# The front part of the next batch in halves of 512 tokens, one PSUM bank each

## The chip, the cores and the metric

The kernel runs on one core of a Trainium2 chip. The metric is the device time of one execution in microseconds (us). Its engines are named as in the profile: PE (TensorE matmul), PEld (its weight loads), DVE (VectorE), ACT (ScalarE), POOL (GpSimd), SP (SyncE, which issues the DMAs).

## What is computed

Eight batches of 1024 tokens with 128 channels go through two residual blocks. In short:

```
xn = layernorm(x)
s  = rwkv(xn)          # token shift, k/v/r products, a scan over tokens in log space, channel mix relu(h@Wck)^2@Wcv
g  = silu(coupling(xn))# 3 cycles: c = sigmoid(mlp4(xn)); xn = xn + f(c) * twist(xn);  mlp4: 128 -> 128 -> 64 -> 32 -> 1, gelu
x  = x + s * g
xn = layernorm(x)
s  = softmax((cos tq . cos tk + sin tq . sin tk) / sqrt(128)) @ V @ Wo   # tq = Q * inv_wave + phase, all 1024 tokens
g  = silu(two layers of windowed attention (8 heads of 64, windows of 64) with a gated gelu MLP, on xn)
x  = x + s * g
```

## The kernel before, in words

Work of one batch falls into a *front part* (`block0`: first layer norm, recurrence, coupling cycles, channel mix, second and third norm, phases and their sines) and the rest: `similarities` (the 16 tiles of cos/sin products and their exponentials), `middle_part` (attention times values), two `layer_part`s and `finish`. The front part is a long dependent chain over whole tiles of 128 channels by 1024 tokens. It has PSUM banks 6 and 7 for itself; the rest uses 0 to 5.

Each engine has one program, run in order, and engines meet through semaphores (`Signal`: `x.at(b, n)` is the value after the n-th raise in turn b). The front part of batch b+1 is threaded between the pieces of batch b: on each engine `block0` is a Python generator, and the code of the other parts calls `next(aside, None)` at fixed places. All engines count the same places: 8 in `middle_part`, then for each of the two layers 40 in the token loop (`for n in range(SLOTS)`, ten values of n with four places each) and 10 in the tail, 108 in all. So the first layer's loop holds places 8 to 47 and its tail 48 to 57, the second layer's 58 to 97 and 98 to 107. A piece of the front part at place k stands in every engine's queue between the same pieces of the layer. There is no planner; the number of bare `yield`s sets the places by hand.

In the token loop, for each n, PE does: the projection of q and k of tile n; first place; the transposes of q and k of tile n-1 (`turn_qk`), the mask, v of tile n, the scores of n-1; second place; the transposes of the weights of n-2 (`turn_p`); third place; weights times values of n-2; fourth place. ACT does: two squares; first place; evictions of q, k and v; second place; the norms (ReLU, Ln, Exp) and two evictions of turned weights; third place; the eviction of the output and the exp of the scores; fourth place. DVE does its three pieces (sums of weights and squares, rotation) before the first two places, and the maximum and the subtraction of the scores before the last two. POOL scales the weights, and after its second place adds and scales the rotated q and k.

In the front part before, a product of 1024 tokens is `two` (L343 to L348: two matmuls of 512 columns into banks 6 and 7), eight transposes are `turn8` (L350 to L354), and each eviction by ACT or DVE takes both banks with one instruction (`both(6)`). So a bank pair is written, then read, then written again. PE has its cycles (L400 to L430) from place 31 on, ten places a cycle; the second norm at 61, the channel mix at 69 to 79, output and phases from 84 on. ACT's table sets matter: Ln and Exp share one, Exp and Tanh another, Gelu and Tanh a third, sines have their own. `tables(ACT.Ln)` (L698 to L701) places a load by hand ahead of a wait; every other load stands right before the activation that needs it (L706).

Of DVE, `moments` (L1029 to L1038) and `normalise` (L1040 to L1043) work over all eight tiles of 128 tokens. The recurrence is L1088 to L1137: three scans, each over 1024 tokens, and element-wise work between them. The cycle's are L1145 to L1151, the reduction of the phases L1205 to L1218. POOL's only front work are the four squarings of the channel mix (L1374).

The first batch's front part runs before the loop (`for _ in block0(0)`), with only the building of the rotary tables between its pieces; the last batch has no front part beside it.

Of the kernel before, what the change touches and what calls it, by code (L numbers as in the profile page):

```python
# [22 lines left out]
ACT = mybir.ActivationFunctionType  # L23
# [69 lines left out]
def build(nc, x_d, front_d, vec_d, layer_d, mlp_d, lvec_d, const_d, table_d, mask_d, out_d):  # L93
    ctx = ExitStack()
    with ctx:
# [78 lines left out]
        mean_c = sb("mean_c", [P, 1])  # L174
        g1 = sb("g1", [P, 1])
# [47 lines left out]
        def sig(name, per=1, raised=0):  # L223
# [14 lines left out]
        xn_ps, hn_ps = sig("xn_ps"), sig("hn_ps")  # L238
        xn_c, h_c = sig("xn_c"), sig("h_c")
        hpad0 = sig("hpad0")  # L240
        mix_a, mixed = sig("mix_a"), sig("mixed")
        k_ps, v_ps, r_ps, k_sb, v_sb = sig("k_ps"), sig("v_ps"), sig("r_ps"), sig("k_sb"), sig("v_sb")
        wkv = sig("wkv_step", 15)
        wkv_exp, wkv_ln, wkv_exp2, wkv_gate, r_sb = (
            sig("wkv_exp", 2), sig("wkv_ln"), sig("wkv_exp2", 2), sig("wkv_gate"), sig("r_sb"))
        x1_ps, ln2_stats, ln2_mv, ln2_log, ln2_rstd = (
            sig("x1_ps"), sig("ln2_stats"), sig("ln2_mv"), sig("ln2_log"), sig("ln2_rstd"))
        h2_t, h2_ps, h2_c = sig("h2_t"), sig("h2_ps"), sig("h2_c")
        mix2 = sig("mix2", 3)
        kc_ps, kc_relu, kc_sq = sig("kc_ps", 4), sig("kc_relu", 4), sig("kc_sq", 4)  # L250
        rc_ps, vv_ps, rc_sb, s_mul, s_done = sig("rc_ps"), sig("vv_ps"), sig("rc_sb"), sig("s_mul"), sig("s_done")

        mean_done, gc_ps, gc_sb, gc_c0 = sig("mean_done"), sig("gc_ps", 3), sig("gc_sb", 3), sig("gc_c0")
        cn_ps, cn_sb = sig("cn_ps", 5 * CYCLES), sig("cn_sb", 4 * CYCLES)
        cycle = sig("cycle", 3 * CYCLES)
        gate0, prod0, prod0_ps, x_new = sig("gate0"), sig("prod0", 2), sig("prod0_ps"), sig("x_new")
        y_in, x_mid_done = sig("y_in"), sig("x_mid_done")
        ln3_stats, ln3_mv, ln3_log, ln3_rstd = sig("ln3_stats"), sig("ln3_mv"), sig("ln3_log"), sig("ln3_rstd")
        y_t, y_ps, y_c = sig("y_t"), sig("y_ps"), sig("y_c")
        qk_ps, theta, reduce_s, reduced = sig("qk_ps", 2), sig("theta", 2), sig("reduce_s", 10), sig("reduced", 2)  # L260
        va_ps, va_sb, abs_s, trig = sig("va_ps"), sig("va_sb"), sig("abs_s", 2), sig("trig", 4)
# [3 lines left out]
        gate1, prod1, prod1_ps, out_done = sig("gate1"), sig("prod1", 2), sig("prod1_ps"), sig("out_done", raised=1)  # L265

# [74 lines left out]
        def _(pe):  # L341
# [15 lines left out]

            def block0(b):

                for _ in range(6):  # L360
                    yield
                pe.wait_ge(hn_t.sem, hn_t.at(b, 1))
                turn8(6, lambda i: hn_tt[:, i, :]).then_inc(hn_ps.sem, 1)
                yield
                yield
                pe.wait_ge(h_c.sem, h_c.at(b, 1))
                turn8(6, lambda i: xn_tt[:, i, :]).then_inc(xn_ps.sem, 1)
                yield
                yield
                yield  # L370

                pe.wait_ge(mixed.sem, mixed.at(b, 1))
                pe.wait_ge(xn_c.sem, xn_c.at(b, 1))
                two(6, w("wk"), z_c[:, :]).then_inc(k_ps.sem, 1)
                yield
                yield
                pe.wait_ge(k_sb.sem, k_sb.at(b, 1))
                two(6, w("wv"), z_c[:, :]).then_inc(v_ps.sem, 1)
                yield
                yield  # L380
                pe.wait_ge(v_sb.sem, v_sb.at(b, 1))
                two(6, w("wr"), z_c[:, :]).then_inc(r_ps.sem, 1)
                yield
                yield

                pe.wait_ge(r_sb.sem, r_sb.at(b, 1))
                pe.wait_ge(mean_done.sem, mean_done.at(b, 1))
# [1135 lines left out]
```

## Time and profile before

| | us |
|---|---|
| median of 3 runs (lowest, highest) | 3514.89 (3514.47, 3515.64) |
| the profiled execution, its own time | 3517.12 |
| its span, first to last instruction | 3515.3 |
| PE busy, share of the span | 2503.3, 71% |
| DVE | 1911.5, 54% |
| ACT | 1629.3, 46% |
| POOL | 955.4, 27% |
| mean granted clock of TensorE | 0.866 |

Busy time is the time in which an engine executes; register, branch, semaphore and DMA-issuing instructions don't count. Matmuls are pipelined, so a busy PE is not PE at its peak. The granted clock is a share of full speed: 1.0 is 2.4 GHz, 0.5 is 1.2 GHz. `x N` is a number of instructions. An engine's idle time is put down to the engine that released it last.

### The profile page before, as it was taken

Reading aid. Unit: us, or ns where it says so; the run is one execution under the profiler, and the core shown is the slowest. Engines: PE = TensorE matmul, PEld = TensorE weight load, DVE = VectorE, ACT = ScalarE, POOL = GpSimd, SP = SyncE. Lnnn points to the kernel's source line nnn. Section 1 sums busy time; section 2 is a strip of 40 time slices with the busy share of each in tenths; the row PEclk is TensorE's granted clock in tenths of the full one; section 3 lists DMA queues with packets and bytes.
Section 4 is the critical chain, followed back from the end, with each engine's and each line's share of the span. In section 5 each row is a group of like instructions: output and inputs, shape, how many; then the busy total and the mean of one; then the engine's idle time right before and its main releaser. Section 6 shows DMA issues by size and latency. Waiting matters only on the chain.

```text
span 3515.3 us, 41272 instructions
## 1 busy us (share of the span) xinstructions
PE 2503.3 (71%) x15792; PEld 1412.6 (40%) x15792; DVE 1911.5 (54%) x2931; ACT 1629.3 (46%) x2507; POOL 955.4 (27%) x420
## 2 busy tenths in 40 slices
PE   3576776867768667776777767787677866778776
PEld 2243334433434434343344433444334433344433
DVE  4237456374564646556464565636556374563654
ACT  3236544364443744446344463445534365443543
POOL 0004142041411414124140332403324042330532
PEclk7688988988889888898888888898888988889898
DMA  1000000100001000010000001000010000000010
GB/s 54 0 28 18 21 19 5 37 16 23 17 4 38 17 25 16 2 40 15 26 16 29 15 12 28 15 31 15 9 30 12 31 18 18 22 8 28 20 34 14
DMA packets 47143, 72.48 MB, mean 21 GB/s; under 512 B 6224, under 2 KB 22992, under 8 KB 46672
## 3 DMA queue, kind: packets, MB, share of 16 engines
q1 hardware_dynamic: 46928, 69.57, 7.5%
q8 instruction: 140, 2.29, 0.3%
q14 instruction: 75, 0.61, 0.1%
HBM read 33.90 MB, written 4.19 MB: 11 GB/s over the span
## 4 chain that ended last, share of the span: by engine, by line
PE 48%; DVE 21%; ACT 15%; issue 12%; POOL 3%; SPq 0%; DMA 0%; DVEq 0%; POOLq 0%; ACTq 0%
PE ps L347 7%; PE ps L507 6%; ACT big L706 5%; PE ps L650 5%; PE ps L623 4%; PE ps L353 3%; PE ps L546 3%; PE ps L519 3%; ACT L706 3%; PE ps L608 3%; PE ps L656 2%; PE ps L547 2%; PE ps L591 2%; PE ps L569 2%; DVE big L1270 2%
## 5 line engine op out<-in xcount | busy, mean ns | idle before, releaser
L706 ACT ACTIVATE big<-ps 128x512 f32<-128x512 f32 x896 | 498.6, 596 | 691.8 <-PE ps L546 282.8
L1392 POOL TENSOR_TENSOR work<-work,big 128x1024 f32<-128x1024 f32 x128 | 346.2, 2705 | 1613.8 <-DVE big L1270 1594.5
L1388 POOL TENSOR_TENSOR work<-work,rden 128x1024 f32<-128x1024 f32 x128 | 248.9, 1945 | 648.5 <-DVE rden L1292 648.5
L1275 DVE TENSOR_REDUCE ssq<-big 128x16 f32<-128x1024 f32 x128 | 154.8, 1210 | 324.2 <-ACT big L706 324.2
L1396 POOL TENSOR_TENSOR work<-work,rn 128x1024 f32<-128x1024 f32 x128 | 299.5, 2339 | 61.6 <-ACT rn L706 54.7
L608 PE MATMUL ps<-layer_w,h_s 128*128 128x512 f32 x256 | 165.8, 734 | 172.1 <-ACT big L706 170.2
L1290 DVE TENSOR_REDUCE den<-work 128x8 f32<-128x1024 f32 x128 | 155.5, 1215 | 235.2 <-ACT work L706 234.5
L591 PE MATMUL ps<-big,v_shift 128*64 128x64 f32 x2048 | 168.9, 242 | 99.1 <-ACT big L706 99.1
L1283 DVE TENSOR_REDUCE top_s<-ps 128x8 f32<-128x1024 f32 x128 | 155.4, 1214 | 127.5 <-PE ps L569 127.5
L347 PE MATMUL ps<-z_c,front_w 128*128 128x512 f32 x256 | 156.7, 743 | 87.3 <-DVE z_c L1078 47.0
L591 PEld LDWEIGHTS ps<-big,v_shift 128*64 128x64 f32 x2048 | 153.0, 155 | 133.3 <-issue 133.3
L546 PE MATMUL ps<-layer_w,h_s 128*128 128x512 f32 x256 | 173.4, 766 | 27.1 <-ACT s_att L706 10.5
L650 PE MATMUL ps<-big,mlp_w 128*128 128x512 f32 (+1 forms) x384 | 181.5, 622 | 0.0
L706 ACT ACT_TABLE_LOAD x136 | 174.5, 1283 | 2.4
L569 PEld LDWEIGHTS ps<-big 64*64 64x64 f32 x4096 | 137.4, 158 | 92.0 <-issue 92.0
L706 ACT ACTIVATE ff<-ps 128x512 f32<-128x512 f32 x128 | 76.0, 593 | 209.2 <-PE ps L591 209.2
L569 PE MATMUL ps<-big 64*64 64x128 f32 x4096 | 172.6, 317 | 0.0
L347 PE MATMUL ps<-xn,front_w 128*128 128x512 f32 x160 | 109.2, 820 | 88.4 <-DVE xn L1137 56.0
L706 ACT ACTIVATE work<-work 128x1024 f32<-128x1024 f32 x128 | 134.8, 1053 | 78.1 <-DVE work L1285 77.9
L581 PE MATMUL ps<-const,work 128*128 128x128 f32 x1024 | 155.2, 300 | 21.1 <-POOL work L1388 21.1
L591 PE MATMUL ps<-big,v_win 128*64 128x64 f32 x2048 | 164.1, 244 | 0.0
L1270 DVE TENSOR_TENSOR big<-ps,rotary_tables 128x512 f32<-128x512 f32 x256 | 163.5, 680 | 0.0
(214 smaller groups left out, 4908.9 us busy)
## 6 DMA issues: line engine op xcount, KB each, us to landing
v_shift<-v_win SPq DMA_DIRECT2D x240, 128.0 KB, 2.3
mlp_w<-in_mlps SPq DMA_DIRECT2D x16, 533.0 KB, 5.1
layer_w<-in_layers SPq DMA_DIRECT2D x32, 256.0 KB, 3.5
layer_w<-in_layers SPq DMA_DIRECT2D x16, 512.0 KB, 5.4
x_in<-in_x SPq DMA_DIRECT2D x8, 512.0 KB, 4.7
out<-work SPq DMA_DIRECT2D x8, 512.0 KB, 3.7
big<-in_table SPq DMA_DIRECT2D x1, 2048.0 KB, 10.0
front_w<-in_front SPq DMA_DIRECT2D x1, 1408.0 KB, 5.7
```

The source lines that it names most:

```text
L347: last = mm(ps[0:rows, bank + c, :], lhsT, rhs[:, c * HALF:(c + 1) * HALF], start=start, stop=stop)
L507: last = mm(ps[:, (n + 2) % 4, :], kf[:, kt * P:(kt + 1) * P], qf[:, c * HALF:(c + 1) * HALF], start=(f == 0), stop=(f == 1))
L546: mm(ps[:, 0, :], cols, wq, start=True, stop=True).then_inc(qk_tile.sem, 1)
L569: last = mm(ps[u * DH:(u + 1) * DH, bank, hp * P:(hp + 1) * P], q_rot[rows, hp, u * DH:(u + 1) * DH], k_rot[rows, hp, i * P + u * DH:i * P ...
L591: last = mm(ps[e * DH:(e + 1) * DH, 2, hp * P + u * DH:hp * P + (u + 1) * DH], v_win[:, i, 2 * hp + e, :] if u else v_shift[:, shift_slot( ...
L608: mm(ps[:, 5, :], h_s[:, n * P:(n + 1) * P], wv, start=True, stop=True).then_inc(v_ps2.sem, 1)
L650: last = mm(ps[0:n, 2 * (u % 3) + k, :], w1[:, o:o + n], ln_c[:, c * HALF:(c + 1) * HALF], start=True, stop=True)
L706: return nc.scalar.activation(out, in_, func, **more)
L1270: last = tt(sin_part[:, :, :, lo:hi], by_head(both(0))[:, :, :, half - lo:DH - lo], by_kind(2, i, lo, hi), ALU.mult)
L1388: add(p, p, each(rden[:, i % 2, :], P), ALU.mult).then_inc(p_norm.sem, 1)
L1392: add(rot[:, i % 2, :], rot[:, i % 2, :], rot_sin, ALU.add).then_inc(rot_sum.sem, 1)
L1396: add(r, r, each(rn[:, i % 2, :], DH), ALU.mult).then_inc(rot_done.sem, 1)
```

## The change

All of `block0` on PE, ACT, DVE and POOL is written by halves c = 0, 1 of 512 tokens. Half c has bank 6+c. Each step of half 0 stands at a place k, that of half 1 at k+1, and the next step of half 0 at k+2 (or at k+1 on the next engine). Signals are counted per half, and where both halves would raise the same one out of order there is one for each (`wkv`, `cycle`, `reduce_s`). `two` becomes `product`, one matmul of 512 columns; `turn8` becomes `turn4`; evictions take one bank. The scans of half 1 start from the last column of half 0. In the coupling network's second and third step each half uses both parts of its own bank with 256 columns. The mean over tokens is summed by halves and then added. The squarings on POOL are eight of 512. Several steps of DVE that had a place each now share one: the cycles begin at place 25 (`CYCLE_0`), the second norm at 55 (`SECOND`), the output at 78 (`OUT0`); the last piece is at place 95. Three points still wait for both halves: the first product of the global net (for `r` of both halves and the mean), the recurrence's use of `r`, and the wrap of the last token before the channel mix.

```
+        CYCLE_0, SECOND, OUT0 = 25, 25 + 10 * CYCLES, 48 + 10 * CYCLES
+        class Place:
+            def until(self, n):
+                while self.now < n:
+                    self.now += 1
+                    yield
 # PE
-                    two(6, w("cn1"), xn[:, :]).then_inc(cn_ps.sem, 1)
-                    yield
-                    yield
-                    pe.wait_ge(cn_sb.sem, cn_sb.at(b, 4 * cy + 1))
-                    for c in range(2):
-                        last = mm(ps[c * 64:(c + 1) * 64, 6, :], w("cn2"), k_c[:, c * HALF:(c + 1) * HALF], start=True, stop=True)
+                    at = CYCLE_0 + 10 * cy
+                    for c in range(2):
+                        yield from place.until(at + c)
...
+                        product(w("cn1"), xn, c).then_inc(cn_ps.sem, 1)
+                    for c in range(2):
+                        yield from place.until(at + 2 + c)
+                        pe.wait_ge(cn_sb.sem, cn_sb.at(b, 8 * cy + c + 1))
+                        for q in range(2):
+                            lo = c * HALF + q * 256
+                            last = mm(ps[q * 64:(q + 1) * 64, 6 + c, 0:256], w("cn2"), k_c[:, lo:lo + 256], start=True, stop=True)
+                        last.then_inc(cn_ps.sem, 1)
...
 # ACT
+                for c in range(2):
+                    yield from place.until(14 + c)
+                    act.wait_ge(v_ps.sem, v_ps.at(b, c + 1))
+                    fn(v_c[:, cols(c)], ps[:, 6 + c, :], ACT.Copy).then_inc(v_sb.sem, 1)
+                    act.wait_ge(wkv[c].sem, wkv[c].at(b, 3))
+                    fn(e_a[:, cols(c)], e_a[:, cols(c)], ACT.Exp).then_inc(wkv_exp.sem, 1)
+                    fn(e_b[:, cols(c)], e_b[:, cols(c)], ACT.Exp).then_inc(wkv_exp.sem, 1)
...
-                    fn(halves(k_c[:, :]), both(6), ACT.Gelu, bias=v("cn_b1")).then_inc(cn_sb.sem, 1)
+                    for c in range(2):
+                        yield from place.until(at + 1 + c)
+                        act.wait_ge(cn_ps.sem, cn_ps.at(b, 10 * cy + c + 1))
+                        fn(k_c[:, cols(c)], ps[:, 6 + c, :], ACT.Gelu, bias=v("cn_b1")).then_inc(cn_sb.sem, 1)
...
+                        yield from place.until(OUT0 + 14 + 2 * n + c)
+                        act.wait_ge(reduced.sem, reduced.at(b, 2 * n + c + 1))
+                        fn(co[:, cols(c)], r[:, cols(c)], ACT.Abs).then_inc(abs_s.sem, 1)
 # DVE
-                scan(top[:, 1:T + 1], k_c[:, :], k_c[:, :], 0.0, ALU.max, ALU.max).then_inc(wkv.sem, 1)
-                yield
-                dve.wait_ge(wkv.sem, wkv.at(b, 1))
-                tt(e_a[:, :], top[:, 0:T], top[:, 1:T + 1], ALU.subtract).then_inc(wkv.sem, 1)
-                yield
-                tt(e_b[:, :], k_c[:, :], top[:, 1:T + 1], ALU.subtract).then_inc(wkv.sem, 1)
+                for c in range(2):
+                    yield from place.until(13 + c)
+                    step = wkv[c]
+                    dve.wait_ge(k_sb.sem, k_sb.at(b, c + 1))
+                    if c:
+                        dve.wait_ge(wkv[0].sem, wkv[0].at(b, 1))
+                    scan(top[:, cols(c, 1)], k_c[:, cols(c)], k_c[:, cols(c)], top[:, HALF:HALF + 1] if c else 0.0, ALU.max, ALU.max).then_inc(step.sem, 1)
+                    dve.wait_ge(step.sem, step.at(b, 1))
+                    tt(e_a[:, cols(c)], top[:, cols(c)], top[:, cols(c, 1)], ALU.subtract).then_inc(step.sem, 1)
+                    tt(e_b[:, cols(c)], k_c[:, cols(c)], top[:, cols(c, 1)], ALU.subtract).then_inc(step.sem, 1)
...
 # POOL
-                    add(relus[j][:, 0:T], relus[j][:, 0:T], relus[j][:, 0:T], ALU.mult).then_inc(kc_sq.sem, 1)
-                    yield
-                    yield
+                    for c in range(2):
+                        yield from place.until(SECOND + 11 + 2 * j + c)
+                        pool.wait_ge(kc_relu.sem, kc_relu.at(b, 2 * j + c + 1))
+                        half = relus[j][:, cols(c)]
+                        add(half, half, half, ALU.mult).then_inc(kc_sq.sem, 1)
```

## Rows read from the trace of the kernel before

**Rows 1.** Windows: window, its length, busy time per engine, clock, DMA; whole phases.
```profile
18.80:193.50 174.70, 89.79 (x274) 41.99 (x274) 76.05 (x148) 56.65 (x67) 7.57 (x4) 0.70 0.00 0
193.50:227.00 33.50, 30.59 (x66) 13.52 (x67) 0.22 (x1) 12.97 (x19) 0.00 (x0) 0.87 0.20 64
1490.00:1922.00 432.00, 314.00 (x1981) 177.19 (x1980) 239.92 (x362) 206.83 (x317) 121.45 (x52) 0.88 0.08 20
3218.00:3515.00 297.00, 220.70 (x1705) 129.70 (x1703) 151.77 (x223) 125.85 (x227) 98.39 (x48) 0.88 0.09 22
```
Columns after the length: PE, PEld, DVE, ACT, POOL (with numbers of instructions), granted clock, DMA share, GB/s.

**Rows 2.** Windows, stretches of one turn and of the last batch.
```profile
1537.60:1643.90 106.30, 70.05 (x539) 39.68 (x537) 79.52 (x75) 66.37 (x103) 50.43 (x19) 0.84 0.08 18
1643.90:1722.50 78.60, 58.50 (x335) 29.14 (x335) 31.99 (x58) 36.71 (x51) 9.94 (x5) 0.91 0.07 23
1722.50:1832.00 109.50, 78.46 (x565) 45.19 (x565) 70.00 (x106) 50.50 (x89) 50.43 (x24) 0.84 0.08 17
1770.20:1783.10 12.90, 11.07 (x99) 6.38 (x97) 7.45 (x9) 8.07 (x15) 9.22 (x5) 1.00 0.10 22
3246.50:3309.40 62.90, 50.62 (x502) 29.45 (x501) 46.93 (x53) 39.21 (x78) 39.25 (x19) 0.95 0.14 30
3309.40:3380.20 70.80, 49.33 (x272) 26.91 (x271) 25.11 (x52) 20.94 (x34) 9.94 (x5) 0.78 0.08 25
```

**Rows 3.** Windows, stretches of the prologue, from the recurrence to the sines.
```profile
38.70:66.50 27.80, 5.26 (x14) 2.39 (x14) 20.45 (x16) 16.50 (x17) 0.00 (x0) 0.68 0.00 0
66.50:118.10 51.60, 32.25 (x85) 10.67 (x85) 9.77 (x9) 11.45 (x13) 0.00 (x0) 0.67 0.00 0
118.10:131.30 13.20, 3.90 (x17) 3.10 (x17) 7.15 (x28) 1.72 (x3) 0.00 (x0) 0.50 0.00 0
131.30:151.90 20.60, 15.03 (x21) 4.89 (x21) 0.00 (x0) 6.47 (x7) 7.57 (x4) 0.69 0.00 1
151.90:175.60 23.70, 11.07 (x33) 6.10 (x33) 10.54 (x30) 3.69 (x5) 0.00 (x0) 0.70 0.00 0
175.60:196.40 20.80, 9.59 (x24) 4.20 (x25) 12.71 (x14) 10.91 (x11) 0.00 (x0) 0.66 0.06 19
```

**Rows 4.** Groups of ACT instructions in a turn (1490 to 1922 us).
```profile
L706 ACT ACTIVATE big<-ps 128x512 f32<-128x512 f32 x115 | 64.1, 595 | 93.1 <-PE ps L546 39.7 <-PE ps L581 23.9 <-PE ps L507 19.7
L706 ACT ACT_TABLE_LOAD x18 | 23.1, 1283 | 0.3
L706 ACT ACTIVATE work<-work 128x1024 f32<-128x1024 f32 x16 | 16.9, 1053 | 11.0 <-DVE work L1285 11.0
L701 ACT ACT_TABLE_LOAD x11 | 14.1, 1283 | 0.2
...
L706 ACT ACTIVATE aa<-ps,vec_four 128x256 f32<-128x256 f32 x3 | 1.4, 466 | 0.0
```

**Rows 5.** Groups of DVE and POOL instructions in the same turn.
```profile
L1270 DVE TENSOR_TENSOR big<-ps,rotary_tables 128x512 f32<-128x512 f32 x32 | 20.4, 680 | 0.0
...
L1107 DVE TENSOR_TENSOR z_c<-k_c,top 128x1024 f32<-128x1024 f32 x1 | 3.3, 3253 | 0.0
...
L1123 DVE TENSOR_TENSOR e_a<-v_c,aa 128x1024 f32<-128x1024 f32 x1 | 1.2, 1216 | 0.0
...
L1388 POOL TENSOR_TENSOR work<-work,rden 128x1024 f32<-128x1024 f32 x16 | 31.2, 1952 | 87.1 <-DVE rden L1292 87.1
```

**Rows 6.** Timeline of ACT: start, duration, instruction, from an exp to the next activation.
```profile
1568.77 1.05 ACT L706 ACTIVATE e_b<-e_b 128x1024 f32<-128x1024 f32 x1
1569.83 1.28 ACT L701 ACT_TABLE_LOAD   x1
1571.13 0.65 ACT L706 ACTIVATE ssq<-ssq,floor 128x16 f32<-128x16 f32 x2
```

**Rows 7.** The chain at 1778 us, and a wait between 1530 and 1644 us.
```profile
1778.75 1.91 PE ps L347 x4
...
PE ps L347 <- DVE z_c L1078: 6.5, 1, 6.5
```

More of the change, by code:

```diff
@@ L248, in build @@
[L248 to L255, printed above, removed]
@@ L379, in block0, with product @@
[L379 to L386, printed above, removed]
+                place = Place()
+                def product(lhsT, rhs, c):
+                    return mm(ps[:, 6 + c, :], lhsT, rhs[:, cols(c)], start=True, stop=True)
+                for c in range(2):
+                    yield from place.until(6 + c)
+                    pe.wait_ge(hn_t.sem, hn_t.at(b, 1))
+                    turn4(c, lambda i: hn_tt[:, i, :]).then_inc(hn_ps.sem, 1)
@@ new lines, in block0 @@
+                for c in range(2):
+                    yield from place.until(OUT0 + 10 + c)
+                    pe.wait_ge(theta.sem, theta.at(b, c + 1))
+                    product(w("ak"), xn1, c).then_inc(qk_ps.sem, 1)
+                for c in range(2):
+                    yield from place.until(OUT0 + 12 + c)
+                    pe.wait_ge(theta.sem, theta.at(b, 2 + c + 1))
+                    for i in range(4):
+                        last = mm(ps[:, 6 + c, i * P:(i + 1) * P], xn1[:, (4 * c + i) * P:(4 * c + i + 1) * P], w("av"), start=True, stop=True)
+                    last.then_inc(va_ps.sem, 1)
@@ L727, in block0 @@
                 fn(rstd[:, 0, :], log_a[:, 0, :], ACT.Exp, scale=-0.5).then_inc(ln0_rstd.sem, 1)
[L728 to L729 removed]
+                yield from place.until(3)
                 act.wait_ge(ln0_logd.sem, ln0_logd.at(b, 1))
                 fn(rstd2[:, :], log_b[:, :], ACT.Exp, scale=0.5).then_inc(ln0_rstd.sem, 1)
[L732 to L735 removed]
@@ new lines, in block0 @@
+                    for c in range(2):
+                        step = cycle[c]
+                        yield from place.until(at + 9 + c)
+                        dve.wait_ge(step.sem, step.at(b, 3 * cy + 1))
+                        dve.wait_ge(cn_ps.sem, cn_ps.at(b, 10 * cy + 8 + c + 1))
+                        tt(e_a[:, cols(c)], e_a[:, cols(c)], ps[:, 6 + c, :], ALU.mult).then_inc(step.sem, 1)
+                        dve.wait_ge(step.sem, step.at(b, 3 * cy + 2))
+                        tt(xn[:, cols(c)], xn[:, cols(c)], e_a[:, cols(c)], ALU.add).then_inc(step.sem, 1)
```

710 lines of the change are left out of this document (338 added, 372 removed).

## The prediction, made before the result

> **What bounds the kernel now.** I read the windows first, by phase. The program has three phases: a prologue, in which the front part of batch 0 runs alone (174.7 us); seven loop turns, each with the layers of one batch and, threaded between their pieces, the front part of the next; and a last batch without any front part [rows 1]; the window of 432 us is a little over a turn. No engine is full in any phase: in the prologue PE is busy 90 of 174.7 us, in a turn 314 of 432, DVE 240, ACT 207 [rows 1]. So order and waits decide, not one engine's sum.
>
> Next I set the same stretches of a turn beside those of the last batch, which has the same layers and no front part. The first layer's token loop (n = 0 to 7) takes 106.3 us against 62.9, the second layer's 109.5 against the like of 62.9, and what lies between, with the first layer's tail, 78.6 against 70.8 [rows 2]. The front part costs about 98 us there, of which the tail hides nearly all of its own share. Over a whole turn it adds 314-221-31 (similarities) = some 62 us of PE work, 88 of DVE, 68 of ACT [rows 1], together 217 for some 101 us of time.
>
> **The change, part by part.** The chance for a gain is that a full-width chain runs one engine at a time: a product on PE, its eviction on ACT, the next product. With one bank per half, ACT evicts half 0 while PE makes half 1.
>
> *Prologue* [rows 3]. In each stretch the engines' busy times nearly add up to the stretch. 38.7 to 66.5 (recurrence) holds 20.45 us of DVE; halves start the coupling network one block of four half-width operations earlier: -3. The three cycles, 51.6 us, hold 32.25 of PE, the rest is ACT and DVE in series; PE alone plus a fill of 1.3 us per cycle gives 36: -15. The norm before the channel mix, 13.2 us with DVE 7.15, PE 3.9, ACT 1.7: -3. The five products and their evictions, 20.6 us with PE 15.0: -5. The value product, the DVE tail behind it, the output and the third norm, 23.7 with PE 11.1, DVE 10.5, ACT 3.7: -5.5. Phases: DVE is nearly full there (12.7 of 20.8 us, all after the first eviction), -2. The first norm (ending at 38.7): -3. Sum 36.5, I take -36. Bounds: -20, if every boundary leaves a hop as now, and -50, if PE is also granted its fast clock more often (it was 0.67 in the cycles, a mix of the 1.2 and 2.4 GHz levels).
>
> *Loop turn, costs.* (a) Table loads. I listed ScalarE's functions in their order slot by slot, layers and front part together: before, that gives 29 loads a turn, 11 by the hand-placed preload and 18 before a function, just what the trace has [rows 4]. The same list for the changed order gives 36. The recurrence keeps 9. The cycles go from 12, with the return, to 17: their GELU halves now also stand on both sides of the layer's exp and of the layer's log. The sines go from 2 to 4, since the layer's exp falls between the halves of one. 7 x 1.283 = 9.0 us a turn. These loads lie mostly in the first layer's loop, where the chain already runs through loads; I put 60% on the path: +5.4. (b) ACT's cost of an instruction. A 128x1024 takes 1053 ns, a 128x512 some 595 [rows 4], so a split costs 0.14; 33 of them, 4.6. Three evictions of 512 become two of 256: 0.14 each, twice that if their bias column costs too. Three of 256 are doubled at 0.466 each: 1.4. Two norms' logs and exps are doubled, taken as two more of 0.47: 0.9. Together 7.5, at 40% on the path +3.1. (c) DVE the same: 1.216 against 2 x 0.680 [rows 5], 0.14 for each of 47, 6.4 us, at half +3.2. (d) POOL's four squarings become eight; no half-width one is in the trace, so from nothing to 0.14 each (DVE's price) and POOL has slack: 0. Costs: +11.7 a turn; bounds +5 (a quarter on the path) and +24 (all of it).
>
> What the rule and the row make of (a): in the trace a load begins 0.01 us after the exp before it ends and the next activation starts 0.02 us after the load [rows 6], so 1.28 us is the whole price. The Trainium skill (ScalarE: Activation LUTs, What ACT_TABLE_LOAD costs) adds a drain of about 1380 ns, 2.66 us for every switch. By it (a) would be 18.6 us instead of 9.0 and the sum some 40 us higher; here no row shows the drain as a gap, so I go by the row.
>
> *Loop turn, gains.* (e) PE's front pieces now stand in odd places of the layer's order, that is behind the scores and before the next projection. There they are paid in full: the 1.91 us product is a link of the chain between the values and the projection [rows 7]. n = 3 of the second layer, with two such products, takes 12.9 us [rows 2], a bare n 62.9/7 = 9.0; n = 4 is its like. With halves, one of two pieces falls between projection and turn, or between turn and values, where PE waits for an eviction anyway (a 128x512 of 595 ns [rows 4] at the least). The front PE work in the second layer's loop is 78.5-50.6 = 28 us [rows 2], half of it 14. Where only products stand I expect 1.6 of 1.9 us an n back, where DVE pieces stand in the same n little: -8. In the first layer DVE and ACT are fuller (DVE 79.5 of 106.3 us), and I count nothing. (f) PE stands in the layer's order until a full-width front result is there: 6.5 us for `z_c` in the first layer's loop [rows 7], as much for `xn` there, and four more of 4.5 to 8 later, 35 us a turn. Half 0 comes after half of the last step; a fifth of it back: -7. Gains -15; bounds -4 (only the second layer's products fit) and -30 (all of (e), half of (f)).
>
> The start of the cycles moves from place 31 to 25, as several DVE steps share a place; the tail then covers the end of the third cycle and the second norm rather than the second and third cycle. DVE gets denser at n = 1 to 4 and the last 6 places become free; both are of the same work, and I cost it at nothing, with DVE's idle 27 us of the 106.3 as the cover. If DVE fills there, it costs what exceeds 106 us, some 4.
>
> New waits: at place 14, ScalarE now waits for three DVE operations that stand one place earlier, with the layer's eviction of values and its exp queued behind; the exp needs DVE's two operations on the scores anyway, so 0 to 2 us a turn, taken as 0. PE now has front pieces behind ScalarE pieces that stand behind the exp of the same n (that is A). No DMA is moved: the load of the next `x` hangs on the copy of `x_mid` as now. Join points stay: the mean, the gate of the recurrence for both halves, the wrap of the second mix. They are on the path as now.
>
> Sum: per turn +11.7-15 = -3.3, taken as -4 for the shorter PE stretches at the slow clock; seven turns -28; prologue -36; last batch 0. From the profiled execution's 3517.1 us (span 3515.3): 3453. The median shown, 3514.9, is 2.2 below that execution: 3451, given as 3450.
>
> **Rivals.**
> A. *ScalarE's loads and fixed costs stay on the path; slower.* Place: n = 4, 5 and 7 of the first layer, where GELU halves flank the layer's exp. The chain of one n then holds exp, four to five loads (5.1 to 6.4 us) and PE's next half, which waits right behind them in PE's order with the turn of q and k queued behind it. For: the chain of the first layer already runs through ACT loads [rows 6]. Against: the kernel before has eight loads at n = 2 and 3 alone, and its first loop is no slower than the second, which has three in all. Price: costs of 20 (most of the 24) with gains of 10: +10 a turn, 70-36 = +34, 3549. It decides from +5.3 a turn on, where it eats the prologue's gain.
> B. *Even.* Costs of 15 with gains of 10, +5 a turn, take back the prologue's 36: 3514.
> C. *Overlap works everywhere.* All of (e), half of (f): -18 a turn, prologue -45: 3344; half of the way from my case, 3397.
> D. *DVE and POOL block each other more.* `z_c` on DVE takes 3.25 us in a turn, an operation of its shape and kind 1.22 [rows 5]. In all, the front part's DVE work is 88 us in a turn and 76 in the prologue, though the rotary tables are in that [rows 1]: at least 12 us. More, shorter operations give POOL more gaps to enter. If as much again is lost, +12: with my -4, +8 a turn, 3517-36+56 = 3537, less 2 against the median, 3535. Against: the excess is POOL's operation, of which there are as many as before. The Trainium skill (SBUF — State Buffer, SBUF: two separate sides) calls the shared pair "an exclusive lock" held for the whole instruction; the excess of 2.03 us beside 1.95 for a POOL operation [rows 5] fits.
>
> That the change doesn't overlap at all (halves run one after the other) is excluded for the prologue by the two banks and the signals of their own.
>
> **Numbers.** My case (a turn -9 to +3, 3410 to 3495): 0.50. C, below 3410: 0.16. A: 0.21. B, within 0.2% (7 us, about what a measurement can tell from no change): 0.07. D: 0.06. So faster 0.50+0.16 = 0.66, same 0.07, slower 0.21+0.06 = 0.27. The range leaves out half of C and a third of A: 3375, between C's half-way point and its full price, to 3555, just above A's price; 0.85 lies within.
>
> **What would show it.** Prologue: similarities start at about 157 us instead of 193.5. Loads: 36 a turn, 1.28 us each. ACT busy in a turn some 224, DVE 246. n = 3 and 4 of the second layer near 11.3 us instead of 12.9. First layer's loop within 3 us of 106. It is wrong if the prologue gains under 20 us, or if the first layer's loop grows beyond 115 us (A), or if DVE's time at equal work grows by more than 10 us (D).

## The result, and the profile of the changed kernel

| | before | after |
|---|---|---|
| median (lowest to highest), us | 3514.97 (3514.47 to 3515.64) | 3417.27 (3415.35 to 3422.38) |
| the profiled execution, its own time | 3517.12 | 3416.34 |
| its span | 3515.3 | 3414.5 |

The ratio is 0.9724, with a 95% interval from 0.9707 to 0.9741: 2.8% faster. The forecast was 3450 with a range of 3375 to 3555.

Where did the 100.8 us of span go? A fixed mark in every batch is the DVE copy `y<-xn` (L1238) that ends a front part. The first one stands at 151.23 us, before at 192.31: the prologue gives 41.1. The last one comes 101.6 us earlier, so the seven turns give 60.5, 8.6 each. The last batch takes 305.1 against 304.3, counted from the last copy. The windows of the changed kernel follow, with the columns of [rows 1]: above the dots the prologue in the stretches of [rows 3], below them one turn from `y` copy to `y` copy, its last four stretches, and one n of the second layer.

```profile
37.40:63.10 25.70, 5.95 (x17) 2.60 (x15) 20.30 (x32) 17.97 (x26) 0.00 (x0) 0.68 0.00 0
63.10:95.20 32.10, 27.59 (x96) 10.14 (x96) 12.63 (x22) 14.79 (x25) 0.00 (x0) 0.88 0.00 1
95.20:105.00 9.80, 3.58 (x17) 2.30 (x17) 7.58 (x32) 2.56 (x6) 0.00 (x0) 0.64 0.00 0
105.00:115.80 10.80, 10.79 (x20) 3.66 (x20) 1.06 (x2) 5.95 (x9) 7.59 (x8) 0.85 0.01 2
115.80:134.70 18.90, 10.38 (x33) 5.36 (x33) 11.04 (x36) 5.11 (x11) 0.47 (x1) 0.84 0.00 0
134.70:153.40 18.70, 7.76 (x25) 3.91 (x25) 14.44 (x26) 13.52 (x21) 0.00 (x0) 0.68 0.00 0
...
1430.10:1849.90 419.80, 312.66 (x1979) 173.07 (x1979) 256.86 (x412) 221.61 (x364) 109.98 (x56) 0.87 0.08 20
1466.60:1582.30 115.70, 75.87 (x552) 41.03 (x551) 92.80 (x101) 75.27 (x123) 43.28 (x20) 0.82 0.08 17
1582.30:1670.00 87.70, 65.15 (x349) 32.24 (x347) 35.66 (x81) 41.85 (x62) 9.40 (x5) 0.87 0.07 20
1670.00:1759.40 89.40, 71.99 (x556) 41.29 (x555) 72.38 (x102) 49.92 (x99) 47.50 (x28) 0.90 0.10 22
1759.40:1849.90 90.50, 66.08 (x341) 35.17 (x340) 43.95 (x75) 42.41 (x64) 9.80 (x5) 0.85 0.01 2
1694.94:1705.96 11.02, 10.99 (x97) 6.25 (x96) 7.42 (x9) 8.15 (x17) 10.38 (x8) 1.00 0.11 24
```

The cycles take 32.1 us where they took 51.6, the five products 10.8 where they took 20.6, and PE is full in the latter (10.79 of 10.80 us). In both PE also has more of its fast level (granted clock 0.88 and 0.85, before 0.67 and 0.69; 1.0 is 2.4 GHz, 0.5 is 1.2 GHz), with fewer pauses ahead of the products. The other stretches shown give 2 to 5 us each.

Every turn can be cut at the same marks: from the `y` copy to n = 0 of the first layer (the mark of an n is its DVE sum of squares, L1275), the first loop to n = 7, the tail with the next layer's start, the second loop to its n = 7, and the end up to the next `y` copy. The mean over turns 2 to 7 (the first turn is 20 and 23 us longer than that, so the difference of the means here is 9.1 us and not 8.6):

| mean of turns 2 to 7, us | to n=0 | first loop | tail | second loop | end | turn |
|---|---|---|---|---|---|---|
| before | 41.4 | 106.8 | 78.6 | 109.5 | 92.2 | 428.4 |
| after | 36.7 | 115.5 | 87.2 | 89.7 | 90.2 | 419.3 |

So the turn's gain is the difference of large parts. The second loop gains 19.8 us; the first loop loses 8.7 and the tail 8.6. The forecast had a gain of 8 in the second loop, and the first loop within 3 us of what it was.

The ACT groups show the table loads of that turn:

```profile
L725 ACT ACT_TABLE_LOAD x24 | 30.8, 1283 | 0.4
L720 ACT ACT_TABLE_LOAD x12 | 15.4, 1283 | 0.2
```

36, as listed by hand before the run, against 29 in [rows 4].

And the chain of work in one n of the second layer's loop, n = 2, in which the front part has only products (start, duration, what; `x2` are the two instructions of one half):

```profile
1693.65 0.43 PE ps L566
1694.08 1.03 PE ps L385 x2
1695.12 0.87 PE ps L576 x8
1695.99 0.21 PE ps L581
1696.20 0.03 issue
1696.24 1.13 PE ps L627 x2
1697.37 0.22 PE ps L581
1697.58 1.03 PE ps L588 x32
1698.62 1.06 PE ps L385 x2
```

The front part's halves (L385) stand one at a time between projection (L566), turns (L576) and scores (L588), and PE hardly waits: it is busy 10.99 of 11.02 us. Before, such an n (n = 3, and n = 4) took 12.9 us with PE busy 11.07 [rows 2]. As the places moved, n = 3 and 4 of the changed kernel hold the value product too and take 12.6 and 15.2 us.

### The profile page after: what moved, and what is told of

Its sections match the earlier page's. It is cut to its first block, busy times and chain, and to the rows that moved or that the text cites. A ratio compares the mean times of both kernels' runs of the same rounds, so it can differ in the third digit from the quotient of the medians.

```text
span 3414.5 us, 42804 instructions
## 1 busy us (share of the span) xinstructions
PE 2497.2 (73%) x15888; PEld 1384.9 (41%) x15888; DVE 2038.5 (60%) x3331; ACT 1755.1 (51%) x2900; POOL 877.1 (26%) x452
## 4 chain that ended last, share of the span: by engine, by line
PE 45%; DVE 26%; issue 13%; ACT 13%; POOL 2%; SPq 0%; DMA 0%; DVEq 0%; POOLq 0%; ACTq 0%
PE ps L526 6%; PE ps L669 5%; PE ps L385 4%; PE ps L642 4%; ACT L725 3%; PE ps L538 3%; ACT big L725 3%; PE ps L610 2%; PE ps L675 2%; PE ps L627 2%; DVE work L1266 2%; DVE big L1270 2%; PE ps L565 2%; PE ps L566 2%; PE ps L576 2%
## 5 line engine op out<-in xcount | busy, mean ns | idle before, releaser
L1393 POOL TENSOR_TENSOR work<-work,big 128x1024 f32<-128x1024 f32 x128 | 315.1, 2462 | 1574.3 <-DVE big L1270 1566.7
L1275 DVE TENSOR_REDUCE ssq<-big 128x16 f32<-128x1024 f32 x128 | 154.9, 1210 | 212.2 <-ACT big L725 212.1
L1397 POOL TENSOR_TENSOR work<-work,rn 128x1024 f32<-128x1024 f32 x128 | 253.3, 1979 | 73.1 <-ACT rn L725 65.6
L385 PE MATMUL ps<-z_c,front_w 128*128 128x512 f32 x256 | 159.4, 732 | 138.4 <-DVE z_c L1079 54.1
L627 PE MATMUL ps<-layer_w,h_s 128*128 128x512 f32 x256 | 162.5, 720 | 79.8 <-ACT big L725 76.7
L669 PE MATMUL ps<-big,mlp_w 128*128 128x512 f32 (+1 forms) x384 | 197.7, 661 | 0.0
L1283 DVE TENSOR_REDUCE top_s<-ps 128x8 f32<-128x1024 f32 x128 | 155.7, 1216 | 69.7 <-PE ps L588 69.4
L565 PE MATMUL ps<-layer_w,h_s 128*128 128x512 f32 x256 | 160.5, 713 | 40.7 <-DVE h_s L1254 19.9
L600 PEld LDWEIGHTS ps<-const,work 128*128 128x128 f32 x1024 | 130.9, 156 | 146.2 <-POOL work L1389 107.4
L725 ACT ACTIVATE big<-ps,lvec 128x512 f32<-128x512 f32 (+1 forms) x128 | 90.7, 708 | 179.1 <-PE ps L669 141.8
L1327 DVE SCALAR_TENSOR_TENSOR ff<-ps,lvec,big 128x512 f32<-128x512 f32 (+1 forms) x96 | 72.0, 750 | 180.9 <-ACT big L725 180.6
L385 PE MATMUL ps<-xn,front_w 128*128 128x512 f32 x160 | 107.4, 762 | 88.6 <-DVE xn L1141 58.8
```

What stands on the lines that cost most here:

```text
L385: return mm(ps[:, 6 + c, :], lhsT, rhs[:, cols(c)], start=True, stop=True)
L565: mm(ps[:, 0, :], cols, wq, start=True, stop=True).then_inc(qk_tile.sem, 1)
L600: last = nc.tensor.transpose(ps[:, bank, hp * P:(hp + 1) * P], p_win[:, i % 2, (a * PAIRS + hp) * P:(a * PAIRS + hp + 1) * P], ident)
L627: mm(ps[:, 5, :], h_s[:, n * P:(n + 1) * P], wv, start=True, stop=True).then_inc(v_ps2.sem, 1)
L669: last = mm(ps[0:n, 2 * (u % 3) + k, :], w1[:, o:o + n], ln_c[:, c * HALF:(c + 1) * HALF], start=True, stop=True)
L725: return nc.scalar.activation(out, in_, func, **more)
```

## Experiments

All kernels of this section compute what the kernels before and after do, except where it is said. The first six change only where pieces stand. "The turn" is the mean of turns 2 to 7.

### The places of the cycles (p31, p28, p30, p37)

```diff
-        CYCLE_0, SECOND, OUT0 = 25, 25 + 10 * CYCLES, 48 + 10 * CYCLES
+        CYCLE_0, SECOND, OUT0 = 31, 31 + 10 * CYCLES, 54 + 10 * CYCLES
```

This is p31: the cycles begin at place 31, as in the kernel before, and so the second norm at 61 and the output at 84. p28, p30 and p37 have 28, 30 and 37 in place of 31 (and 51, 53 and 60 in place of 54).

> The changed kernel (halves) with the places of before: the cycles begin at 31, the second norm at 61, the output at 84. By its place list it has 35 table loads a turn instead of 36. Theory H (the halves' overlap makes the gain of the loop, and the denser places cost in the first layer): prologue as in the changed kernel (copy of y at 151), the first layer's token loop falls from 115.7 to some 108 us, the second's rises from 89.4 to some 98, the whole 3400 to 3430 us. Rival P (starting the cycles at 25, which empties the second layer, makes the gain of the loop): turns of 427 us as before the change, so only the prologue's 41 us are left: 3470 to 3480.

> The changed kernel with the cycles from place 28 on, second norm 58, output 81: by the place list 31 table loads a turn, five fewer, as the GELU halves fall on one side of the layer's exp. If loads stand on the path at some 60%: -4 us a turn, 3385 to 3395. If they are covered, only the shift shows: 3405 to 3425.

> Halves with cycles from place 30, second norm 60, output 83: by the place list 30 table loads a turn, five fewer than with place 31. If loads weigh as in the two runs without them (half of their time on the path), 3.3 us a turn faster than place 31 less what one place costs: 3270 to 3300. If the position beside tails and scores rules: 3295 to 3320.

> Halves with everything after the recurrence six places later than before the change: cycles 37, second norm 67, output 90, last piece at 107; by the place list 31 loads a turn. Theory S: more of the second cycle stands beside the first tail and the whole end of the phases beside the second tail, which hide it: a turn of 390 to 402 us, 3210 to 3290. Rival: the second loop now holds the end of the cycles as well and loses what the first gains: 3290 to 3330.

| | cycles at | median us | ratio to before (95%) | first loop | tail | second loop | end | turn | loads a turn |
|---|---|---|---|---|---|---|---|---|---|
| after | 25 | 3417.3 | 0.972 (0.971, 0.974) | 115.5 | 87.2 | 89.7 | 90.2 | 419.3 | 36 |
| p28 | 28 | 3347.7 | 0.953 (0.951, 0.956) | 111.2 | 84.4 | 89.0 | 88.5 | 409.6 | 31 |
| p30 | 30 | 3341.1 | 0.950 (0.947, 0.953) | 108.8 | 81.6 | 96.2 | 85.1 | 408.5 | 30 |
| p31 | 31 | 3293.9 | 0.937 (0.935, 0.939) | 110.3 | 77.6 | 94.4 | 84.2 | 402.8 | 35 |
| p37 | 37 | 3349.0 | 0.951 (0.949, 0.953) | 101.4 | 83.0 | 94.0 | 95.2 | 410.7 | 31 |

p31 is 6.3% faster than the kernel before and 3.6% faster than the changed one. That is far more than I had expected of it, and the one constant is worth more than the whole change as it was made. None of the four fell within a range that I had named: p31 and p28 came lower, p30 and p37 higher. The loads don't decide: p30 has five fewer a turn than p31, 6.4 us of ACT, and its turn is 5.7 us longer. What moves is which stretch the front part burdens: with later cycles the first loop is shorter (115.5 down to 101.4, though p30 is 1.5 below p31), while the end is longest where the sines stand last (95.2) or beside the last n (90.2), and shortest between. The constant also sets on which of the four places of an n a piece falls, and there p31 alone is like the kernel before. No run separates this from the stretch.

The first loop's part can be located. From n = 4 to n = 5 it takes 20.0 us in the changed kernel and in s61 (below), whose cycles begin at 25, and 15.1 us in p28, p30, p31 and p37. The first products of the cycles, one for each half, stand there, and their input `xn` is the recurrence's last result. Below are the second half's `xn` on DVE and its product on PE, in the changed kernel and then in p31:

```profile
1543.46 0.69 DVE L1141 SCALAR_TENSOR_TENSOR xn<-e_a,xn 128x512 f32<-128x512 f32 x1
1544.30 2.04 PE L385 MATMUL ps<-xn,front_w 128*128 128x512 f32 x2 [6.84 <-DVE xn L1141]
...
1489.84 0.69 DVE L1141 SCALAR_TENSOR_TENSOR xn<-e_a,xn 128x512 f32<-128x512 f32 x1
1506.63 1.02 PE L385 MATMUL ps<-xn,front_w 128*128 128x512 f32 x2
```

With the cycles at 25, PE waits 6.8 us for `xn` (in s61 as well), with the layer's pieces queued behind. In p31 `xn` of this half is done 16 us before its product, and PE doesn't wait. The wait is the longer as two of DVE's operations just ahead, L1136 and L1139, take 2.71 and 2.27 us there instead of 0.69.

### Only the later part put back (s61), and the recurrence spread (spread31)

```diff
-        CYCLE_0, SECOND, OUT0 = 25, 25 + 10 * CYCLES, 48 + 10 * CYCLES
+        CYCLE_0, SECOND, OUT0 = 25, 31 + 10 * CYCLES, 54 + 10 * CYCLES
```

> The changed kernel with only its later part moved back: cycles from place 25 as changed, but the second norm at 61 and the output at 84 as before the change; by the place list 39 table loads a turn, three more. Theory S (the second norm beside the first layer's tail, and the phases beside the second layer's loop instead of its tail, cost most of the 16.5 us a turn between this kernel and the one with all at its old places): tail 76 to 80 instead of 87, end 84 to 85 instead of 90, second loop 94; first loop as in the changed kernel, 113 to 117: 3310 to 3340 us. Rival (the dense recurrence and the early cycles cost it): 3380 to 3420.

3329.88 us, ratio 0.946 (0.944 to 0.948). The turn is 407.3: 12.0 of p31's 16.5 us come from the places of the second norm, the output and the phases, and 4.5 from those of the cycles, though s61 has the most loads of all (39). The time lies in the range of theory S, but not where that had it: the tail takes 84.7 us (76 to 80 was expected) and the second loop 87.8 (94). Of the 12.0, 5.6 lie in the end, 2.5 in the tail, 1.9 in the second loop, 1.6 in the first loop and 0.3 ahead of it. The split depends on the order of the two moves, as s61 also has a gap of six places between the cycles and the second norm: against p31 its tail is 7.1 us longer and its second loop 6.6 shorter.

```diff
 # p31, and in the recurrence (DVE)
-                    yield from place.until(19 + c)
+                    yield from place.until(21 + c)
...
-                    yield from place.until(21 + c)
+                    yield from place.until(25 + c)
...
-                    yield from place.until(23 + c)
+                    yield from place.until(28 + c)
```

(ACT's log, its second exps and its gate follow at 20, 23 and 24.)

> Halves, cycles from 31, and the recurrence spread over places 13 to 29 instead of 13 to 24, so that DVE has no stretch of three n without a gap; 34 table loads a turn by the list. If a full DVE in the first loop is what compressing cost: the first token loop falls from 110.3 to 104 to 108 us: 3255 to 3280. If loads and PE rule there: 3285 to 3305.

3296.45 us, ratio 0.937 (0.934 to 0.940), p31's own time; the first loop takes 109.6 against 110.3. That is the range in which a full DVE is not what costs, but two effects stand against each other in it. From n = 3 to n = 4 the loop takes 15.5 us instead of 19.9, so fuller use of the free places does relieve it. But the recurrence now ends after the cycles have begun, and PE waits for it, here already at the first half's product:

```profile
1502.55 2.08 PE L385 MATMUL ps<-xn,front_w 128*128 128x512 f32 x2 [4.74 <-DVE xn L1141]
```

There, from n = 5 to n = 6, it takes 17.8 us instead of 11.8. No run spreads the recurrence and leaves room behind it.

Where the 5.6 us of the end are lost can be seen. ACT in the changed kernel (start, duration, instruction, and the idle time before), then DVE:

```profile
1767.54 1.05 ACT L725 ACTIVATE work<-work 128x1024 f32<-128x1024 f32 x1
...
1777.17 1.28 ACT L725 ACT_TABLE_LOAD   x1
1778.47 0.72 ACT L725 ACTIVATE e_a<-e_a,const 128x512 f32<-128x512 f32 x1
...
1780.21 1.28 ACT L725 ACT_TABLE_LOAD   x1
1782.93 1.06 ACT L725 ACTIVATE work<-work 128x1024 f32<-128x1024 f32 x1 [1.43 <-DVE work L1285]
```

```profile
1772.42 2.00 DVE L1213 TENSOR_SCALAR z_c<-z_c 128x512 f32<-128x512 f32 x1
1774.46 2.15 DVE L1216 SCALAR_TENSOR_TENSOR k_c<-z_c,k_c 128x512 f32<-128x512 f32 x3
1776.64 0.43 DVE L1218 TENSOR_SCALAR k_c<-k_c 128x512 f32<-128x512 f32 x1
...
1777.90 2.14 DVE L1216 SCALAR_TENSOR_TENSOR v_c<-z_c,v_c 128x512 f32<-128x512 f32 x3
1780.07 0.43 DVE L1218 TENSOR_SCALAR v_c<-v_c 128x512 f32<-128x512 f32 x1
1780.42 1.22 DVE L1283 TENSOR_REDUCE top_s<-ps 128x8 f32<-128x1024 f32 x1
1781.67 1.23 DVE L1285 TENSOR_TENSOR work<-ps,top_s 128x1024 f32<-128x1024 f32 x1
```

Between the exps of the last two tiles of scores (1767.54 and 1782.93) lie 15.4 us. In the last batch, without a front part, the same gap is 9.9 us, in p31 10.0 and in s61 10.5, so against s61 this place alone makes 4.9 of the 5.6 us. DVE reduces three of the four phase halves (L1211 to L1218) in front of the last maximum (L1283), and the exp waits for it. The sines' loads stand in ACT's order around it, but they are not the cause: in notab_after (below), where they are gone, the gap is still 15.4 us. In p31 DVE looks like this:

```profile
1710.12 1.23 DVE L1285 TENSOR_TENSOR work<-ps,top_s 128x1024 f32<-128x1024 f32 x1
...
1715.57 2.00 DVE L1211 TENSOR_SCALAR z_c<-k_c 128x512 f32<-128x512 f32 x1 [0.25 <-issue]
...
1730.56 0.43 DVE L1218 TENSOR_SCALAR v_c<-v_c 128x512 f32<-128x512 f32 x1
1730.90 0.68 DVE L1308 TENSOR_TENSOR y<-y,ps 128x512 f32<-128x512 f32 x1
```

The last subtraction of the scores (L1285) is through before the first reduction begins, and no exp waits for a reduction. All four halves are done at 1731.0, and the sums of `y` (L1308) follow. The copy `h_s<-y` behind those sums begins 37.3 us after n = 7 in p31 and 46.6 us after it in the changed kernel; of these 9.3 us, 6.0 are left at the end of the turn.

A small piece of the tail's loss, 0.9 of its 9.6 us against p31, is of the same kind. In the changed kernel's chain the second norm's statistics stand between the layer's last sum and the next layer's norm:

```profile
1662.74 0.76 DVE y L1333
1663.50 0.02 issue
1663.53 0.89 DVE stats L1036 x4
```

### The same places without halves (full_compact)

From the kernel before: bare `yield`s are taken out, so that its cycles begin at 25, its second norm at 55 and its output at 78, full width as it was.

```diff
 # PE, ahead of the cycles
-                for _ in range(10):
+                for _ in range(4):
 # ACT
-                for _ in range(7):
+                for _ in range(2):
 # POOL
-                for _ in range(71):
+                for _ in range(65):
```

(One more of ACT's and six of DVE's in the recurrence go as well.)

> The kernel before (full width) with the places of the changed one: steps of the recurrence share places on DVE, the cycles begin at 25, the second norm at 55, the output at 78. Theory H: no gain, the first layer's loop grows by some 5 to 9 us, the second's falls by about as much: 3505 to 3545. Rival P: most of the loop's gain is here: 3445 to 3470, with the prologue at 192 as before.

3560.96 us, ratio 1.012 (1.009 to 1.015): 1.2% slower, and above the range of theory H. The first loop grows by 7.3 us as expected and the second falls by 13.4, but the tail grows by 11.0, which I had not foreseen. Together with p31 it makes the table that divides the change into its two parts, in us of a turn:

| | cycles at 31 | cycles at 25 | moving costs |
|---|---|---|---|
| full width | 428.4 (before) | 436.3 (full_compact) | +7.9 |
| halves | 402.8 (p31) | 419.3 (after) | +16.5 |
| halves give | -25.6 | -17.0 | |

The corners differ in two more things. The loads a turn are 29 (before), 34 (full_compact), 35 (p31) and 36 (after). So part of the +7.9 is five more loads: some 3.5 us, an estimate from the share of a load that the runs below show. And the recurrence shares places in all but the kernel before; spread31 shows that with halves and at p31's places this makes no difference in total. PE's wait for the recurrence ahead of the first product is 10.3 to 12.1 us in full_compact and at most 6.3 in the kernel before.

### Halves at the same place (same_place)

```diff
-                    yield from place.until(6 + c)
+                    yield from place.until(6)
...
```

and so at all 58 of them: both halves of every step stand at one place, one behind the other.

> The changed kernel with half 1 at the place of half 0 in every step, so the two halves stand side by side in each engine's queue, as the two matmuls of one bank pair did. Theory H with my step (e) (a half hides where PE waits for an eviction, because pieces alternate): the prologue stays at 151 us, the turn loses most of its 9 us: 3450 to 3475. Rival: it is the finer signals alone that help, where the halves stand is no matter: 3405 to 3430.

3467.22 us, ratio 0.986 (0.984 to 0.988); the prologue is as in the changed kernel (the `y` copy at 150.61). The turn is 427.2, so the alternation of places is worth 7.9 us a turn: 6.7 in the second loop (96.4 against 89.7), 2.9 in the tail, 0.6 ahead of the first loop, nothing in the end, and 2.3 lost in the first loop. What is left, halves with a bank and a signal each but no alternation, gives 436.3 - 427.2 = 9.1. The loads hardly enter here: 34, 35 and 36 a turn in full_compact, same_place and the changed kernel.

### What the table loads cost (notab_after, notab_before)

```diff
-                        fn(k_c[:, cols(c)], ps[:, 6 + c, :], ACT.Gelu, bias=v("cn_b1")).then_inc(cn_sb.sem, 1)
+                        fn(k_c[:, cols(c)], ps[:, 6 + c, :], ACT.Relu, bias=v("cn_b1")).then_inc(cn_sb.sem, 1)
```

Every Gelu, Tanh and Sin of the front part is a Relu (with a small scale in some), so that its function is another; the instructions and shapes stay. The results are no longer the reference's. Six loads a turn are left in each, those of the layers.

> The changed kernel with every GELU, tanh and sine of the front part replaced by a ReLU of the same shape and operands (results are not the reference's): 31 of 36 table loads a turn fall away, 39.8 us of ScalarE. If 60% of a load is on the path, as I put it: -24 us a turn, 3225 to 3270. If loads are covered in this kernel: 3380 to 3417. If all of them are on the path: 3130.

> The same in the kernel before: 24 of 29 loads a turn fall away, 30.8 us of ScalarE. At 60% on the path: -18.5 us a turn, 3370 to 3400. If the seven loads that the change adds are on the path at that share, the changed kernel gains 38 us more by this edit than the kernel before does; if they are covered, no more.

After: 3269.8 us, ratio 0.929 (0.927 to 0.931), the turn 399.4. Before: 3392.86 us, 0.965 (0.962 to 0.968), the turn 411.4. The changed kernel loses 30 loads, 38.5 us of ACT, and gains 19.9 (52%); the kernel before loses 23, 29.5 us, and gains 17.0 (58%). In other words, the change gains 9.1 us a turn with the front part's loads and 12.0 without them, so its seven more loads cost some 2.9 us. In the whole time the changed kernel gains 25 us more by this edit than the kernel before does; 38 were expected at 60% on the path. At the share of 52 to 58% they would have cost 4.7 to 5.2: not every load costs the same. Much of the tail's loss hangs on them: without the loads the tail falls by 10.2 us in the changed kernel and by 5.1 in the kernel before, so 5.1 of the 8.6 us by which the change made it longer are gone.

### What POOL's length costs (pool_half_after, pool_half_before)

```diff
-                    add(rot[:, i % 2, :], rot[:, i % 2, :], rot_sin, ALU.add).then_inc(rot_sum.sem, 1)
+                    add(rot[:, i % 2, 0:HALF], rot[:, i % 2, 0:HALF], rot_sin[:, 0:HALF], ALU.add).then_inc(rot_sum.sem, 1)
```

The same for the other two POOL operations of the layers: half of the rotated q and k is not added or scaled, and half of the weights is not normalised.

> The changed kernel with POOL's three operations of a tile cut to half their columns (the other half of the weights and of q and k is left unscaled and unadded, so results are not the reference's). If DVE's longer operations beside POOL (rival D of the prediction) stand on the path: DVE's busy time of a turn falls from 257 us by 10 or more, and this kernel gains more than the one before does by the same edit, by 3 us a turn or more: 3417 to some 3250. If they are covered: both gain alike.

> The same cut in the kernel before: DVE falls from 240 us a turn by some 6 to 8, since about half of its longer operations' excess goes; the turn falls by what POOL's part of the layer's own chain gives, 10 to 20 us: 3375 to 3445.

After: 3286.86 us, 0.935 (0.932 to 0.938), the turn 403.4, 15.9 less. Before: 3432.6 us, 0.976 (0.973 to 0.980), the turn 417.6, 10.8 less. The windows over a whole turn of each, in the order after and before:

```profile
1380.40:1783.20 402.80, 307.45 (x1979) 170.95 (x1979) 239.60 (x413) 221.35 (x364) 65.29 (x56) 0.89 0.08 21
```

```profile
1462.90:1883.30 420.40, 309.72 (x1967) 176.47 (x1967) 228.84 (x363) 204.84 (x314) 75.33 (x52) 0.87 0.08 20
```

With shorter POOL operations DVE's busy time for the same DVE work falls by 17.3 us (256.9 to 239.6) in the changed kernel and by 11.1 in the kernel before, where I had expected 6 to 8. So DVE's waiting inside its operations did grow with the change. What it costs in time is less clear, as POOL is itself in the layers' chain: the last batches, which have no front part, fall by 17.7 and 16.7 us. Of the 5.1 us a turn by which the change gains more, I can't say how much is blocking.

## Why the prediction came out as it did

The direction and the range held, the time was 33 us too high. Of its steps, two missed by far more than that and stood against each other, so that the sum came near is luck.

**Prologue, -36.** Measured -41.1 at the `y` copy and -43.0 at the start of the similarities: 153.4 us, the forecast was 157. (They start at 196.4 in the kernel before; the 193.5 of the prediction is the edge of a window.) By stretch up to there, forecast and measured: first norm -3 and -1.3 (19.9 to 18.6 us), recurrence -3 and -2.1, cycles -15 and -19.5, second norm -3 and -3.4, products -5 and -9.8, value product to third norm -5.5 and -4.8, phases -2 and -2.1. The surplus is in the cycles and the products, 4.5 and 4.8 us, and PE's busy time for the same work fell there by 4.7 and 4.2 us with the higher granted clock. That stood in the bounds and not in the sum.

**Table loads.** The count of 36 was exact. Their price was 2.9 us a turn, not 5.4, though the average share of a load on the path, 52 to 58%, is near the 60% taken. The Trainium skill (ScalarE: Activation LUTs, What ACT_TABLE_LOAD costs) puts 2.66 us on a switch; the 30 loads taken out would then be 79.8 us (an estimate from that page). The turn fell by 19.9 with them, about half of the 38.5 us that their rows show, so by this trace the row's 1.28 us is the ceiling.

**Fixed costs.** ACT is busy 221.6 us in the turn, forecast 224. DVE is busy 256.9, forecast 246; the miss is not in the 0.14 us of a split. In the prologue, where POOL hardly works, DVE's time from 18.8 us up to the mark is 81.2 us against 74.9, and these 6.3 are what the splits were to cost. The rest of the turn's +16.9 is longer operations beside POOL, some 11 us:

```profile
L1106 DVE TENSOR_TENSOR_SCAN e_a<-e_a,e_b 128x512 f32<-128x512 f32 x2 | 4.4, 2204 | 0.0
L1114 DVE TENSOR_TENSOR z_c<-k_c,top 128x512 f32<-128x512 f32 x2 | 3.4, 1706 | 0.1
L1136 DVE SCALAR_TENSOR_TENSOR e_a<-e_a,aa 128x512 f32<-128x512 f32 x2 | 3.4, 1701 | 0.1
...
L1085 DVE TENSOR_TENSOR mean_c<-mean 128x1 f32<-128x1 f32 x1 | 1.8, 1815 | 0.0
L1117 DVE TENSOR_SCALAR e_b<-z_c 128x512 f32<-128x512 f32 x2 | 0.8, 419 | 0.0
...
L1106 DVE TENSOR_TENSOR_SCAN e_a<-e_a,e_b 128x512 f32<-128x512 f32 x2 | 2.5, 1252 | 0.1
...
L1136 DVE SCALAR_TENSOR_TENSOR e_a<-e_a,aa 128x512 f32<-128x512 f32 x2 | 1.4, 692 | 0.1
L1114 DVE TENSOR_TENSOR z_c<-k_c,top 128x512 f32<-128x512 f32 x2 | 1.4, 691 | 0.1
...
L1085 DVE TENSOR_TENSOR mean_c<-mean 128x1 f32<-128x1 f32 x1 | 0.2, 159 | 0.0
```

These are DVE groups of the changed kernel (busy, mean ns): the first five in the turn, the last four in the prologue. The fifth, with one input, is not longer in the turn. This was rival D's mechanism, and its own sign (DVE beyond +10 us) was met. Its price of 12 us in the turn's time was not: the turn got shorter. And what DVE lost POOL gained: its time fell from 121.5 to 110.0 us, as its operations wait less behind DVE's shorter ones.

**Alternation of places (e), -8.** Measured -7.9, but the forecast had all of it in the second loop. There it is 6.7; the tail gave 2.9 and the first loop took 2.3, for neither of which the step had a term. The n with only products takes 11.0 us (forecast 11.3), but it is n = 2 and not n = 3 and 4, which took 12.6 and 15.2: the shift of the places had been left out here too. In p31, where the places are those of before, n = 3 and 4 take 9.6 and 11.0.

**Finer waits (f), -7: the halves' gain was mis-sized.** Halves without alternation give 9.1 us net of their costs. With one more load and my 6.3 for the fixed costs of ACT and DVE that is some 16 gross (an estimate). At the old places it is more still: the halves give 25.6 net against my 3.3, which is all that the bounds left (costs of 5 with gains of 30). But waits of PE for the front part, the mechanism that I gave, account for less than half of it. The one that I had quoted [rows 7] is still there in the changed kernel, and longer:

```profile
PE ps L385 <- DVE z_c L1079: 7.5, 1, 7.5
```

In all, PE's idle time straight before pieces of the front part is 54.3 us a turn in the kernel before, 53.4 in the changed one and 45.5 in p31. At equal places and without alternation it falls from 48.2 (full_compact) to 41.1 (same_place): these 7.1 us are the 7 of the forecast. The other 9 of the 16 must come from elsewhere, the sum had no term for them, and no run says where they are.

**The places, costed at nothing: the step that failed.** It was seen (31 to 25, the tail covering other work, the last six places free) and dismissed as the same work in another place. It costs 7.9 us a turn at full width and 16.5 with halves, seven times over 55 and 115 us, the whole size of the change (at full width some 3.5 of the 7.9 are five more loads). The allowance of "some 4" was for DVE filling the first loop; that loop grew by 8.7 to 115.5, beyond the 115 that I had named as the sign of A. But A's place and price are not what it was: p31, with 35 loads, has a first loop of 110.3, and with the front part's loads gone the changed kernel still needs 107.7 where the kernel before then needs 96.9. And three quarters of the 16.5 us come from the second norm and what follows it, for which my reasons had nothing. Two places are shown: in the end, reductions of the phases ahead of the last tile's maximum (4.9 us), and in the first loop PE's wait of 6.8 us for the recurrence's end, which six places more hide in p31 (4.9 us more from n = 4 to n = 5). The prediction had taken DVE's idle time there as the cover and not asked whether the recurrence would be done. Of the tail's 8.6 us, 5.1 hang on table loads; the rest stays open.

**Rivals.** A and B (slower, even) asked for a turn 10 and 5 us longer; it got 8.6 shorter. C (overlap works everywhere, 3344) is where the halves by themselves go: p31 is at 3294, below it. The forecast came near 3417 because the halves' net gain was put too low by 13 to 22 us a turn, and the cost of moving, 8 to 16.5, was left out.

## What to carry to other kernels

Where one stream of work is threaded by hand between the pieces of another, a change that shifts the thread is two changes: price the finer steps and the new places apart, and run both corners, as here a single constant was worth 3.6%. Look above all at two spots: what stands ahead of the last reductions of a loop, and the gap between the end of one chain and the first piece that needs its result, which hides a wait as long as it is wide enough. Never cost a shift at nothing because the work is the same. And after a split in halves, look at the listed waits again: here the turn got shorter while the wait quoted for it stayed, so the gain has to be placed by a run and not by a share of the waits. In the prologue the granted clock rose where PE's pauses shrank, and PE was busy 8.9 us less in the cycles and the products.

## What the runs showed of the hardware

- A DVE operation that starts beside a POOL operation can wait until that one ends, however small it is itself: the addition of one column (128x1) took 1815 ns in a turn and 159 ns in the prologue; it began at 1485.55 us and ended at 1487.36, and a POOL operation ran from 1485.00 to 1487.35. An operation with one input can do the same: in p31 L1211 began at 1715.57 beside a POOL operation of 1715.40 to 1717.29 and took 2.00 us, elsewhere 0.42. Cutting DVE's work into shorter pieces raised the time it loses so by some 11 us a turn, and POOL's own time fell by 11.5. The Trainium skill (SBUF — State Buffer, SBUF: two separate sides) speaks of an exclusive lock for the whole instruction; these rows agree.
- POOL's half-width squaring takes 1040 ns, the full one 1893, so a split costs 0.19 us there, against 0.14 on DVE.
- A load of ACT's tables costs on average 52 to 58% of its 1.283 us in the kernel's time, here where ACT is busy half of a turn.
